# Experts' steps of a Perceiver block with constant addresses, their first step prepared while self-attention drains

**Profile.** How to read it: one execution, slowest core, us unless ns; L and a number is a source line. 1 busy time by engine, 2 the same in 40 slices (tenths; PEclk the granted TensorE clock), 3 DMA queues, 4 the chain that set the end, 5 groups by cost and what they waited for, 6 DMA issues and landing times.

```text
span 1391.7 us, 45724 instructions
## 1 busy us (share of the span) xinstructions
PE 1292.1 (93%) x15671; PEld 976.8 (70%) x15671; DVE 1167.6 (84%) x3416; ACT 1114.4 (80%) x1886; POOL 712.9 (51%) x557
## 2 busy tenths in 40 slices
PE   5898999999997699986999999999999999999998
PEld 3676778778776588843767667777777777777776
DVE  4799988999998689887999988788878887889885
ACT  3598999999996657655898978888888888888886
POOL 7276777777776865531444433333333333333333
PEclk9899999999998679997999999999999999999999
DMA  5875766766763288800000000000000000000000
GB/s 157 231 211 161 188 187 181 191 185 186 195 172 90 42 216 219 220 14 1 2 1 0 0 1 1 0 0 0 0 0 0 0 0 0 2 8 15 8 17 16
DMA packets 196207, 108.54 MB, mean 78 GB/s; under 512 B 89740, under 2 KB 194028, under 8 KB 196076
## 3 DMA queue, kind: packets, MB, share of 16 engines
q1 hardware_dynamic: 122032, 84.65, 21.9%
q10 hardware_dynamic: 74044, 22.17, 7.2%
HBM read 67.62 MB, written 39.03 MB: 77 GB/s over the span
## 4 chain that ended last, share of the span: by engine, by line
PE 46%; DVE 3%; issue 2%; ACT 1%; DVEq 0%; ACTq 0%
PE pair L1787 22%; PE pair L1769 20%; PE pair L1776 2%; PE pair L1808 1%; PE pair L1799 1%; DVE hs L1693 1%; ACT gf L1614 0%; DVE w1p L1046 0%; DVE gl L1679 0%; DVE w2p L1050 0%; DVE rw L38 0%; DVE st L1640 0%; DVE xl L1740 0%; ACT gh L1619 0%; DVE rs L53 0%
## 5 line engine op out<-in xcount | busy, mean ns | idle before, releaser
L1601 POOL TENSOR_TENSOR gl<-gf,gh 128x1024 f16<-128x1024 f32 x128 | 286.5, 2239 | 480.4 <-ACT gh L1619 480.4
L1614 ACT ACTIVATE gf<-pair,b1c 128x512 f32<-128x512 f32 x512 | 327.2, 680 | 98.3 <-PE pair L1769 97.0
L1787 PE MATMUL pair<-w2p,gh 128*128 (+1 forms) x4096 | 357.3, 219 | 0.0
L1787 PE MATMUL pair<-w2p,gl 128*128 (+1 forms) x2048 | 349.6, 219 | 0.0
L1769 PE MATMUL pair<-xh,w1p 128*128 128x512 f16 x1024 | 329.2, 383 | 9.8 <-ACT gf L1614 8.2
L1787 PEld LDWEIGHTS pair<-w2p,gh 128*128 128x128 f16 x4096 | 319.7, 98 | 23.0 <-issue 0.4
L405 POOL TENSOR_TENSOR pl<-p,ph 128x1024 f16<-128x1024 f32 x128 | 273.1, 2134 | 118.5 <-ACT ph L462 118.4
L1619 ACT ACTIVATE gh<-gf 128x1024 f16<-128x1024 f32 x256 | 270.6, 1057 | 24.0
L1679 DVE SCALAR_TENSOR_TENSOR gl<-gf,gh 128x1024 f16<-128x1024 f32 x128 | 160.8, 1256 | 83.5 <-ACT gh L1619 81.3
L1787 PEld LDWEIGHTS pair<-w2p,gl 128*128 128x128 f16 x2048 | 200.3, 98 | 0.0
L1769 PE MATMUL pair<-xl,w1p 128*128 128x512 f16 x512 | 196.1, 383 | 0.0
(11 more groups left out here) (240 smaller groups left out, 2448.8 us busy)
## 6 DMA issues: line engine op xcount, KB each, us to landing
KS<-k_parts_dram SPq DMA_DIRECT2D x64, 384.0 KB, 4.4
k_parts_dram<-kh SPq DMA_DIRECT2D x64, 256.0 KB, 3.4
cx<-in_ctx_dram ACTq DMA_DIRECT2D x30, 512.0 KB, 4.5
k_parts_dram<-kl SPq DMA_DIRECT2D x64, 128.0 KB, 3.6
w1p<-in_L_ffn_w_dram SPq DMA_DIRECT2D x8, 512.0 KB, 5.8
w2p<-in_L_ffn_w_dram SPq DMA_DIRECT2D x8, 512.0 KB, 7.6
QS<-q_parts_dram ACTq DMA_DIRECT2D x128, 24.0 KB
K<-k_parts_dram SPq DMA_DIRECT2D x8, 384.0 KB
```

The costliest lines, as they stand in the source:

```text
L1601: pool.tensor_tensor(gl[u.m2][:, 0:h, :], gf[u.m2][:, 0:h, :], gh[u.m2][:, 0:h, :], ALU.subtract).then_inc(d_loP, 1)
L1614: act.activation(gf[u.m2][:, c, :], hb[c][:, :], ACT.Gelu, scale=1.0 / WS, bias=b1c[:, u.step.expert(u.e), c]).then_inc(d_g, 1)
L1787: last = pe.matmul(yb[v.m2][:, t * D:(t + 1) * D], g[:, c, t * P:(t + 1) * P], w2p[:, le, part, c, :].rearrange("p a h -> p (a h)"), start ...
```

**Old kernel.**

| what | value |
|---|---|
| median of 3 runs | 1394.58 us (1393.76 to 1394.69) |
| the profiled execution's own time | 1394.39 us |
| its span | 1391.7 us |
| TensorE matmul busy | 1292.1 us (93%) |
| VectorE busy | 1167.6 us (84%) |
| ScalarE busy | 1114.4 us (80%) |
| GpSimd busy | 712.9 us (51%) |
| granted TensorE clock, mean | 0.967 |

**Computes.**

```python
def _moe_layer(x, rw, rb, g, b, w1, b1, w2, b2):
    logits = jnp.einsum('bsh,he->bse', x, rw) + rb
    probs = jax.nn.softmax(logits, axis=-1)
    vals, idx = jax.lax.top_k(probs, K)
    vals = vals / vals.sum(axis=-1, keepdims=True)
    mu = x.mean(axis=-1, keepdims=True)
    xc = x - mu
    xhat = xc * jax.lax.rsqrt((xc * xc).mean(axis=-1, keepdims=True) + EPS)
    xe = xhat[None] * g[:, None, None, :] + b[:, None, None, :]
    h = jax.nn.gelu(jnp.einsum('ebsh,ehf->ebsf', xe, w1) + b1[:, None, None, :], approximate=False)
    y = jnp.einsum('ebsf,efh->ebsh', h, w2) + b2[:, None, None, :]
    expert_out = x[None] + y
    comb = jnp.einsum('bsk,bske->bse', vals, jax.nn.one_hot(idx, E, dtype=x.dtype))
    return jnp.einsum('bse,ebsh->bsh', comb, expert_out)
...
x = x + _L0_xattn_ref(_layernorm(x, axis=-1), ctx_1024, ctx_1024, ...)
x = x + _L0_attn_ref(_layernorm(x, axis=-1), L0_attn_W_qkv, ...)
x = x + _L0_ffn_ref(_layernorm(x, axis=-1), ...)   # 4 layers of _moe_layer
```

**Change tried.** The expert steps are no longer run by three engine loops whose body holds two steps with computed addresses, but written out one after the other, with constant addresses. Step 0 of the experts is prepared while self-attention drains: the moments of the first 24 tiles and the first eight normalised tiles come one step earlier, four more tiles follow in the drain, VectorE computes there the moments of steps 0 and 1 and the normalised rows of step 0, and TensorE transposes these. `attended_late` is cut to the moments of the last eight tiles and stands in the drain, and a one-column gelu is issued there. In the experts' block, before the first unit, ScalarE makes the high half of one more expert's weights and four tiles; the other 16 tiles are made in steps 1 and 2, eight in each. The tanh of step 0 stands behind the gelus of its first unit, and the outputs of experts 2 and 3 wait for their low weights, which are made in step 0. In steps 1 to 6 `low_weights` runs after units 2 and 3 in place of 0 and 2.

```diff
+        d_acc, d_hs = sem("d_acc"), sem("d_hs")
+        d_ln, d_x, d_xT = sem("d_ln"), sem("d_x"), sem("d_xT")
...
             act.activation(hs[:, t, :], xs[:, t, :], ACT.Identity, scale=rs3[:, t:t + 1],
-                           bias=nb3[:, t:t + 1]).then_inc(d_acc, E)
+                           bias=nb3[:, t:t + 1]).then_inc(d_hs, 1)
@@ -1246,16 +1252,6 @@
                                 high_weights(act, (6, 7).index(at[0]))
-                            if at == (NBLK, 1):
-                                act.wait_ge(c_s, HEAD + 4)
-                                act.wait_ge(e_ln, HEAD + RSTD_STEPS + 1)
-                                for t in range(FIRST_HS):
-                                    attended(act, t)
-                            if at in ((NBLK, 1), (NBLK, 2)):
-                                high_weights(act, 1 + w)
@@ -1298,6 +1294,20 @@
                                 act.activation(pr[i][:, :, :, :], dif[w % 2][:, :, :, :], ACT.Exp).then_inc(c_exp, 1)
+                            if at == (7, 3):
+                                act.wait_ge(c_s, HEAD + 4)
+                                act.wait_ge(e_ln, HEAD + RSTD_STEPS + 1)
+                                for t in range(8):
+                                    attended(act, t)
+                            if at == (NBLK, 0):
+                                act.activation(warm[:, :], gain[:, 0:1], ACT.Gelu)
+                                high_weights(act, 2)
+                            if at == (NBLK, 1):
+                                for t in range(8, 12):
+                                    attended(act, t)
+                            if at == (NBLK, 2):
+                                act.wait_ge(e_b1, LE)
+                                act.activation(b1r[:, :], bank[1][0:LE, 0:F], ACT.Copy).then_inc(e_cols, 1)
@@ -1334,19 +1344,6 @@
                                 constants()
-                            if at in ((7, 2), (7, 3)):
-                                dve.wait_ge(c_st, NT + HEAD)
-                                for t in range((w - 2) * HEAD // 2, (w - 1) * HEAD // 2):
-                                    dve.bn_aggr(mv3[:, t, :], st2[:, t, :]).then_inc(e_ln, 1)
-                            if at == (NBLK, 0):
-                                a = slice(0, HEAD)
-                                dve.wait_ge(e_ln, HEAD)
-                                inverse_deviation(dve, seed, rs3[:, a], rw3[:, a], rt3[:, a], mv3[:, a, 1], e_ln, HEAD)
-                                dve.scalar_tensor_tensor(nb3[:, a], mv3[:, a, 0], -1.0, rs3[:, a], ALU.mult, ALU.mult).then_inc(e_ln, 1)
-                            if at in ((7, 3), (NBLK, 1), (NBLK, 2), (NBLK, 3)):
-                                le = w % 4 if at[0] == NBLK else 0
-                                dve.wait_ge(e_b1, le + 1)
-                                low_weights(dve, le)
@@ -1386,11 +1383,52 @@
                                              xs[:, bass.ds(y, 1), :].rearrange("p a c -> p (a c)")).then_inc(c_st, 1)
+                            if at in ((7, 0), (7, 1)):
+                                dve.wait_ge(c_st, NT + HEAD)
+                                for t in range(w * HEAD // 2, (w + 1) * HEAD // 2):
+                                    dve.bn_aggr(mv3[:, t, :], st2[:, t, :]).then_inc(e_ln, 1)
+                            if at == (7, 2):
+                                a = slice(0, HEAD)
+                                dve.wait_ge(e_ln, HEAD)
+                                inverse_deviation(dve, seed, rs3[:, a], rw3[:, a], rt3[:, a], mv3[:, a, 1], e_ln, HEAD)
+                                dve.scalar_tensor_tensor(nb3[:, a], mv3[:, a, 0], -1.0, rs3[:, a], ALU.mult, ALU.mult).then_inc(e_ln, 1)
+                            if at == (NBLK, 0):
+
+                                dve.wait_ge(d_hs, 8)
+                                for k in range(8):
+                                    dve.bn_stats(st8[:, k, :], hs[:, k, :]).then_inc(d_ln, 1)
+                                dve.wait_ge(d_ln, 8)
+                                for k in range(8):
+                                    dve.bn_aggr(mv8[:, k // 4, k % 4, :], st8[:, k, :]).then_inc(d_ln, 1)
+                            if at == (NBLK, 1):
+                                flat = lambda r: r[:, :, :].rearrange("p i k -> p (i k)")
+                                dve.wait_ge(d_ln, 16)
+                                inverse_deviation(dve, seed, flat(rs8), flat(rw8), flat(rt8),
+                                                  mv8[:, :, :, 1].rearrange("p i k -> p (i k)"), d_ln, 16)
+                                for k in range(4):
+                                    dve.tensor_scalar(xc[:, k, :], hs[:, k, :], mv8[:, 0, k, 0:1], rs8[:, 0, k:k + 1],
+                                                      ALU.subtract, ALU.mult).then_inc(d_x, 1)
+                            if at in ((7, 3), (NBLK, 1)):
+                                le = (7, NBLK).index(at[0])
+                                dve.wait_ge(e_b1, le + 1)
+                                low_weights(dve, le)
+                    def attended_late():
+                        b = slice(HEAD, NT)
+                        done = HEAD + RSTD_STEPS + 1
+                        for t in range(HEAD, NT):
+                            dve.bn_aggr(mv3[:, t, :], st2[:, t, :]).then_inc(e_ln, 1)
+                        dve.wait_ge(e_ln, done + NT - HEAD)
+                        inverse_deviation(dve, seed, rs3[:, b], rw3[:, b], rt3[:, b], mv3[:, b, 1], e_ln, done + NT - HEAD)
+                        dve.scalar_tensor_tensor(nb3[:, b], mv3[:, b, 0], -1.0, rs3[:, b], ALU.mult, ALU.mult).then_inc(e_ln, 1)
+
                     blocks(step, prepare)(dve)
+                    dve.wait_ge(c_st, 2 * NT)
+                    attended_late()
...
                                       cols[:, 64:64 + LE * FC].rearrange("p (x c) -> p c x", c=FC), ALU.add)
+
@@ -1469,26 +1507,25 @@
                                               stop=(le == LE - 1)).then_inc(e_b1, 1)
-                    BIAS1 = {(6, 2): (0, 1), (6, 3): (1, 2), (7, 0): (2, 3), (7, 1): (3, 4), (7, 2): (4, 6), (7, 3): (6, 8),
-                             (8, 0): (8, 10), (8, 1): (10, 12), (8, 2): (12, 14), (8, 3): (14, 16)}
+                    BIAS1 = {(6, 2): (0, 1), (6, 3): (1, 2), (7, 0): (2, 4), (7, 1): (4, 6), (7, 2): (6, 8), (7, 3): (8, 10),
+                             (8, 0): (10, 12), (8, 1): (12, 14), (8, 2): (14, LE)}
                     blocks(step)(pe)
+                    pe.wait_ge(d_x, 4)
+                    pe.wait_ge(c_oc, NT)
+                    for k in range(4):
+                        last = pe.transpose(bank[6][:, k * P:(k + 1) * P], xc[:, k, :], ident[:, :])
+                    last.then_inc(d_xT, 1)
...
                     last.then_inc(e_T, 1)
-
@@ -1545,14 +1582,14 @@
-                    before = None if isinstance(it, int) and c == 0 or not attend else Step(eng, it, c - 1) if isinstance(it, int) else \
+                    before = None if isinstance(it, int) and c <= 0 or not attend else Step(eng, it, c - 1) if isinstance(it, int) else \
...
                         unit(u, v, nxt, third, e, final)
-                        if splits and split and e % 2 == 0:
-                            split(eng, 2 * cur.n + (E - 2 + e // 2))
+                        if splits and split and e in split_units:
+                            split(eng, 2 * cur.n + (E - 2 + split_units.index(e)))
@@ -1564,18 +1601,12 @@
                 run(0, 0, False)
-                with eng.Fori(0, SPLITS // 2) as it:
-                    for k in range(2):
-                        run(it, 1 + k, False, splits=True)
+                for s in range(1, 1 + SPLITS):
+                    run(0, s, False, splits=True)
...
                     ready()
-                with eng.Fori(SPLITS // 2, LAST // 2 - 1) as it:
-                    for k in range(2):
-                        run(it, 1 + k, False)
-                with eng.Fori(LAST // 2 - 1, NSTEP // 2 - 2) as it:
-                    for k in range(2):
-                        run(it, 1 + k, True)
-                run(0, NSTEP - 3, True)
+                for s in range(1 + SPLITS, NSTEP - 2):
+                    run(0, s, s >= LAST - 1)
@@ -1622,20 +1653,33 @@
                             act.activation(xh[f.m2][:, :], tbk[:, :], ACT.Copy).then_inc(d_xh, 1)
-                        if f and e == 3:
-                            act.wait_ge(d_r, RSTEPS * (f.n + 1))
+                        if f and e == 1 and not u:
+                            high_weights(act, 3)
+                            for t in range(12, 16):
+                                attended(act, t)
+                        at = (u.step.n, e) if u and isinstance(u.step.n, int) else None
+                        if at in LATER:
+                            if LATER[at][0] == HEAD:
```

(112 more changed lines are left out.)

**After the run.** Run time went down by 0.73%.

| | before | after |
|---|---|---|
| median | 1394.17 us (1393.49 to 1394.69, 4 runs) | 1384.59 us (1382.07 to 1385.07, 4 runs) |
| profiled execution, its span | 1394.39, 1391.7 us | 1384.22, 1382.4 us |
| TensorE matmul busy | 1292.1 us | 1289.2 us |
| VectorE busy | 1167.6 us | 1203.8 us |
| ScalarE busy | 1114.4 us | 1120.9 us |

The ratio is 0.9927 (95% interval 0.9914 to 0.994): 0.7% faster, 9.6 us, where 21.5 us were forecast.

The account below looks back on a forecast made before the run. TensorE was taken as the bound where the change acts. Savings of 15 - 2 + 9.5 - 1 = 21.5 us gave a forecast of 1373 us, range 1364 to 1382.

Parts of the forecast that it names:

- the opening: From self-attention's end to step 1's transposes: these come near 636 instead of 650.7, 15 us less.
- the fuller drain: End of self-attention, which takes over moments, normalising and tiles for VectorE and ScalarE: perhaps 2 us lost.
- the loops written out: Expert steps unrolled: the loop's share of the lost time gone, 9 to 10 us, entered as 9.5.
- the six steps that split weights: Eight more tiles in each of steps 1 and 2 put about 3 us on ScalarE: 1 us net loss.
- the long straight code would starve TensorE of instructions: Strongest way to slower: 0.8 us more in each of 28 steps eats all gain, about 1396; slower given 0.04.
- tanh's place in ScalarE's queue: At the opening, tanh ahead of gelu waits 12.28 us for VectorE's routing; gelu ahead of it begins near 629, not 644.9.

**Why the forecast of 21.5 us was twice the measured gain.**

**What decided it.** The changed kernel is 9.6 us faster (1384.59 against 1394.17 us). The forecast had added up 15 us at the opening less 2 for the fuller drain, 9.5 for the loops written out, and 1 us of loss in the six steps that split weights. The two gains are there: TensorE reaches the transposes of step 1's normalised rows 10.6 us sooner, and the 23 steps from step 8 to step 31 are 8.4 us shorter. Two waits of TensorE, which the forecast lacked, give 10 us back, 5 each: one in the first step, one just before step 7. With the second taken away alone, by letting TensorE ask for the split weights one step later, the kernel took 1376.25 us, ratio 0.9874 to the kernel before instead of 0.9927, which is 7 us.

**The step that failed: splitting steps.** The forecast looked at how busy ScalarE and VectorE are in the six splitting steps, and put a net loss of 1 us on them. It did not follow where the last low weights are made. The change makes them after units 2 and 3 instead of 0 and 2, while TensorE still asks for all of them before step 7. The timeline of VectorE in the changed kernel at the end of step 6's splitting:

```profile
804.10 1.11 DVE L1724 SCALAR_TENSOR_TENSOR hs<-pair,comb,hs 128x128 f32<-128x128 f32 x4
...
805.42 0.75 DVE L1046 SCALAR_TENSOR_TENSOR w1p<-w1p,gain 128x512 f16<-128x512 f32 x1
806.08 0.68 DVE L1050 SCALAR_TENSOR_TENSOR w2p<-w2p 128x512 f16<-128x512 f32 x1
```

and TensorE, which starts 0.11 us after the second of these ends:

```profile
806.87 0.59 PE L1808 MATMUL pair<-xh,w1p 128*128 128x512 f16 x1 [5.15 <-DVE w1p L1046]
```

The wait was 1.7 us before the change. The clock fell to 1.2 GHz behind the longer wait (a mean granted clock of 0.80 of 2.4 GHz over the next 10.1 us), so that these twelve matmuls took 4.8 us instead of 2.8, and the step 30.6 us against 25.6 before. The expert awaited here serves the last layer, at step 24 and later. Putting the split back after units 0 and 2 instead brought nothing (1383.84 us): the wait fell to 1.4 us and its stretch by 4.1 us, and the five steps ahead got 5.4 us longer. So it was the place of the wait that cost. The work that the forecast did count, eight more tiles for ScalarE in each of steps 1 and 2, may well have cost its 1 us: these two stretches took 48.5 us instead of 47.4. The three behind them gained it back, 69.9 instead of 71.1.

**The other step that failed: the opening was counted only as far as step 1's transposes.** The forecast put step 1's transposes near 636, with 2 us of it lost again to the drain, and took the lead there as won. They came at 640.1, and the step behind them took 28.0 us instead of 23.0. In it VectorE makes the moments of step 2 and the routing in one go, ahead of the weighted sum for which TensorE waits 2.8 us (and behind that wait the mean granted clock is 0.77 for 7.0 us); one operation on four columns took 2.07 us because GpSimd's subtraction had begun 0.08 us earlier. VectorE and GpSimd in the changed kernel:

```profile
651.59 0.86 DVE L1684 BATCH_NORM_STATS2 st<-hs 128x6 f32<-128x128 f32 x4
...
653.40 2.14 POOL L1632 TENSOR_TENSOR gl<-gf,gh 128x1024 f16<-128x1024 f32 x1 [4.02 <-ACT gh L1650]
653.48 2.07 DVE L49 SCALAR_TENSOR_TENSOR rs<-rs 128x4 f32<-128x4 f32 x1
...
655.98 0.16 DVE L49 SCALAR_TENSOR_TENSOR rs<-rs 128x4 f32<-128x4 f32 x1
...
659.86 1.13 DVE L1724 SCALAR_TENSOR_TENSOR hs<-pair,comb,hs 128x128 f32<-128x128 f32 x4
```

The same operation takes 0.16 us in the line below it. With GpSimd's subtraction left out in the first two steps the stretch took 23.3 us, the wait 0.4 us; with four of VectorE's weight operations replaced by short fills instead, still 27.1 us. So the step does not get long without the holds, and the weights moved into it are not the cause. The holds alone are not new, though: the kernel before has one of 2.11 us just ahead of a weighted sum (663.56), and TensorE does not wait there. New is that moments and routing stand together ahead of one sum, 13.2 us behind the sum before it instead of 7.7. That this order turned the hold into a wait is read from the two traces; no run puts the moments back where they were, so it is not shown by itself. By the Trainium skill, page "SBUF — State Buffer", section "Who interferes with whom", a VectorE instruction with two SBUF inputs contends with a GpSimd instruction that reads SBUF and not with one that only writes it; these traces agree, as the same two-input operations run in 0.16 us beside GpSimd's fill of the tile.

**The drain was mis-sized.** It was counted at 2 us. VectorE's last six residual adds of self-attention stretch over 14.5 us before (606.1 to 620.6) and 17.9 us after (609.0 to 626.9), 3.4 us more, and behind them VectorE makes the late moments, for which ScalarE idles 5.99 us at the boundary. Moved out of the drain, the late moments let the boundary wait fall to 2.60 us and the kernel to 1380.98 us (ratio 0.9899 instead of 0.9927, with intervals that overlap a little). Some 3 us of the later start (606.1 against 609.0) lie ahead of the drain; kernels with the same code up to there differ by 3.8 us in it (605.9 to 609.6), so it is not put down to the change. From the first of these adds to step 1's transposes the kernel took 31.1 us instead of 44.6, 13.5 less, where the forecast had 13: its net was met although the drain cost more than 2 us, so it had put the rest of the opening's gain too low, and that the two errors cancelled is luck.

**What was right.** The plain steps: counted at 9 to 10 us for the loops, measured 8.4. The trace puts it almost wholly on one place, the router's matmuls, which cost 0.71 us a step in the loop over steps 7 to 22 and 0.30 written out; why they cost more there stays open, as the loop over the last steps computes their weights' address too and has them in 0.36 to 0.47 us. With the loops written out and nothing else changed, steps 8 to 31 are 8.3 us shorter as well, yet that kernel took 1391.26 us, for its steps from 2 to 8 are 4 us longer and its self-attention ended 3 us later: in the splitting steps VectorE's half of the subtraction started 0.06 us behind GpSimd's and took 3.16 us. That the long straight code would starve TensorE of instructions did not come about; it runs steps of 22.7 us to the end. Also right was that tanh's place in ScalarE's queue held the first gelu: it begins 10.4 us sooner, at 634.5, though not at 629 as forecast, for the boundary came late.

**The sum.** 10.6 - 5.0 + 0.2 - 5.0 + 8.4 = 9.2 us between the profiled executions, against 9.6 by the medians. In the forecast's terms: the opening 5.6 where 13 were counted, the splitting steps -4.8 where -1 was, and the loops 8.4 where 9.5 were.

**What to carry to other kernels.**

When a producer is moved later within a step, find the wait that asks for its result and ask when the result is first used: a wait for everything at one point makes the last one early. A gain at an opening is counted at the first point from which both kernels run alike, not at the first landmark. And a TensorE wait of a few microseconds has a price beyond itself when the clock falls behind it: here 5.15 us of waiting cost 7.

**What was not expected of the hardware.**

- A VectorE operation of 0.16 us with both inputs in SBUF took 2.07 us when GpSimd's subtraction of 2.14 us began just ahead of it; the weighted sums, which read PSUM, and the moments (0.86 us for four at 675.48 in the kernel before, beside a subtraction from 674.80) were not held. A one-input scaling of 16 columns was held even by GpSimd's fill, 0.94 us.
- Which of the two engines is held, where both subtract at nearly the same moment, turned on 0.02 to 0.06 us, so a change of the schedule elsewhere can lengthen steps that it does not touch.
- The router's twelve small matmuls (four columns each) cost 0.41 us more in the loop over steps 7 to 22 than written out, although the other matmuls of the loop, whose addresses are computed too, kept their 2.59 and 2.68 us (one group of 48 took 2.74). In the loop over steps 23 to 28 they took 0.36 to 0.47 us. What sets the two loops apart is not shown.
